# ScalarE's order in a two-stream attention loop: turned cross copies between the second counts, and one self exponential ahead of the turned self copies

**Trace summary.** One profiled execution on the slowest core, in us unless ns is written; L12 is line 12 of the kernel. 1 busy time (PEld: TensorE's weight loads), 2 busy tenths in 40 slices (PEclk: granted clock), 3 DMA queues, 4 the chain that ended last, 5 costly groups with the idle time before them and its releaser, 6 DMA issues.

```text
span 1984.9 us, 36191 instructions
## 1 busy us (share of the span) xinstructions
PE 1542.5 (78%) x9826; PEld 1052.6 (53%) x9826; DVE 1471.0 (74%) x3706; ACT 1506.8 (76%) x3759; POOL 304.4 (15%) x1060
## 2 busy tenths in 40 slices
PE   4566566666888888878888888888768989888991
PEld 2344343544455555545555555455435656556891
DVE  3888989888899999879889888798974323452525
ACT  4888878887899998878899988888955444554670
POOL 1111111111111111111111111111100000030116
PEclk8677778787899999979999999899879999999996
DMA  3000000000001000000010001000000024211334
GB/s 109 9 14 11 9 19 15 12 9 25 19 18 28 20 20 17 25 25 17 18 38 20 20 18 35 15 18 12 20 9 12 22 88 164 89 60 41 102 101 129
DMA packets 58210, 71.90 MB, mean 36 GB/s; under 512 B 6288, under 2 KB 51088, under 8 KB 57744
## 3 DMA queue, kind: packets, MB, share of 16 engines
q1 hardware_dynamic: 54928, 61.11, 10.1%
q0 software_dynamic: 3072, 8.39, 1.4%
HBM read 50.47 MB, written 19.01 MB: 35 GB/s over the span
## 4 chain that ended last, share of the span: by engine, by line
PE 34%; issue 23%; DVE 20%; ACT 16%; POOL 3%; DVEq 2%; DMA 1%; ACTq 0%; POOLq 0%; SPq 0%
PE sc L585 5%; PE bank_b L755 5%; PE bank_a L576 4%; PE ox_ps L599 4%; ACT side_unused L872 4%; PE pt L591 4%; DVE next L1100 3%; DVE ps_sb L1135 3%; DVE below L1089 3%; ACT s_sb L864 3%; PE sc L840 2%; DVE neg_max L1144 2%; ACT px_sb L895 2%; ACT side L876 2%; ACT ps_T L901 2%
## 5 line engine op out<-in xcount | busy, mean ns | idle before, releaser
L872 ACT ACTIVATE side_unused<-s_sb,neg_cut 128x512 bf16<-128x512 f32 x512 | 366.9, 741 | 2.1 <-POOL neg_cut L470 2.1
L1144 DVE TENSOR_REDUCE neg_max<-sc 128x1 f32<-128x512 f32 x256 | 163.9, 681 | 140.4 <-PE sc L585 140.4
L591 PE MATMUL pt<-ident,ps_sb 128*128 128x128 f32 x1024 | 154.1, 296 | 105.1 <-ACT px_T L907 59.6
L1135 DVE SCALAR_TENSOR_TENSOR ps_sb<-s_sb,found,ps_sb 128x512 f32<-128x512 f32 x256 | 181.4, 745 | 72.5 <-ACT ps_sb L885 37.9
L895 ACT ACTIVATE px_sb<-sc,neg_max 128x512 f32<-128x512 f32 x256 | 174.9, 696 | 60.6 <-DVE neg_max L1144 60.0
L864 ACT ACTIVATE s_sb<-sc 128x512 f32<-128x512 f32 x256 | 152.2, 610 | 88.2 <-PE sc L585 87.6
L591 PEld LDWEIGHTS pt<-ident,ps_sb 128*128 128x128 f32 x1024 | 120.2, 150 | 155.7 <-issue 95.7
L876 ACT ACTIVATE side<-s_sb,neg_cut 128x512 bf16<-128x512 f32 x256 | 185.0, 737 | 18.2 <-POOL neg_cut L454 18.0
L907 ACT COPY px_T<-pt 128x512 f32<-128x512 f32 x256 | 140.6, 609 | 64.2 <-PE pt L591 62.6
L885 ACT ACTIVATE ps_sb<-s_sb,neg_top 128x512 f32<-128x512 f32 x256 | 173.2, 739 | 0.0
L591 PE MATMUL pt<-ident,px_sb 128*128 128x128 f32 x1024 | 150.9, 290 | 26.6 <-ACT px_sb L895 19.5
(11 more groups left out here) (224 smaller groups left out, 3232.3 us busy)
## 6 DMA issues: line engine op xcount, KB each, us to landing
ws_pair<-w_self SPq DMA_DIRECT2D x96, 128.0 KB, 2.0
wx_pair<-w_cross SPq DMA_DIRECT2D x96, 128.0 KB, 2.0
x_pages<-blank SPq DMA_DIRECT2D x3, 1664.0 KB, 14.2
x_page<-x_pages SPq DMA_DIRECT2D x39, 128.0 KB, 2.1
y_rows<-y_page SPq DMA_DIRECT2D x39, 128.0 KB, 1.7
w_gu<-w_gate_up SPq DMA_DIRECT2D x8, 512.0 KB, 4.9
x_T<-xT SPq DMA_DIRECT2D x4, 512.0 KB, 3.9
x_res<-x SPq DMA_DIRECT2D x4, 512.0 KB, 4.1
```

Of the source, the lines that this page charges most:

```text
L591: last = nc.tensor.transpose(bank[:, c * P:(c + 1) * P], probs_tile[:, c * P:(c + 1) * P], ident[:])
L872: ins = nc.scalar.activation(side_unused[:, i, :], s_sb[:, j, i, :], ACT.Sign, bias=neg_cut[:, j, c, i:i + 1], scale=1.0, accum_out=sides[ ...
L1135: nc.vector.scalar_tensor_tensor(out=ps_sb[:, i, :], in0=s_sb[:, g % RING, i, :], scalar=found[:, g % RING, 1, i:i + 1], in1=ps_sb[:, i, : ...
L1144: nc.vector.tensor_reduce(neg_max[:, k:k + 1], sc[h][:], AX.X, ALU.max, negate=True).then_inc(max_ready, 1)
```

**Old kernel.**

- median of three runs: 1984.24 us
- profiled execution, its own time: 1986.69 us
- its span in the trace: 1984.9 us
- mean granted TensorE clock: 0.897
- busy: TensorE, VectorE, ScalarE, GpSimd: 1542.5, 1471.0, 1506.8, 304.4 us
- busy from 560 to 1400 us: the same four: 715.6, 734.2, 761.2, 130.3 us

**Reference program.**

```python
dots = einsum('bhid,bhjd->bhij', q, k) * scale
thresh = top_k(dots, 51)[0][..., -1:]
attn = softmax(where(dots >= thresh, dots, mask_value))
x = layernorm(x + (attn @ relu(v)) @ W_out.T + b_out)
...
x = layernorm(x + softmax(q_x @ k_x.T * scale_x) @ v_x @ w_o + b_o)
x = layernorm(x + experts(x))
```

**Patch.** In an iteration with a second count and a cross group, ScalarE's order was four counts, then the two copies of the turned cross tiles; it becomes two counts, the two copies, two counts. At the end of an iteration the first of the two exponentials of group p - 2 moves from behind the last two turned self copies of group p - 3 to a place in front of them. The number of instructions is the same.

```diff
                 if cut is not None:
-                    for i in range(GT):
-                        count(cut, 1, i)
+                    count(cut, 1, 0)
+                    count(cut, 1, 1)
                 if crossing is not None:
                     copy_turned_cross(2 * crossing)
+                if cut is not None:
+                    count(cut, 1, 2)
+                    count(cut, 1, 3)
...
                 if crossing is not None:
                     exp_cross(2 * crossing + 1, 0)
                     exp_cross(2 * crossing + 1, 1)
+                if soon is not None:
+                    exp_self(soon, 0)
                 if old is not None:
                     copy_turned_self(old, 2)
                     copy_turned_self(old, 3)
...
                 if soon is not None:
-                    exp_self(soon, 0)
                     exp_self(soon, 1)
```

**Estimate beforehand.** The prediction took ScalarE, nearly always busy, to close the loop where both streams run. Its terms, 18 us wait for the cut - 6 us mask + 5 us self copies = 17 us slower, gave 2001 us, range 1984 to 2019.

**After the run.** The kernel now needs 2.3% more time.

The kernel after takes 2029.96 us (median of 4 runs, 2027.88 to 2030.52) against 1984.32 us (4 runs): ratio 1.0233, 95% interval 1.0215 to 1.0250, so 45.6 us slower. The profiled execution took 2030.12 us, its span is 2028.3 us.

What follows compares the result with a forecast made beforehand.

Steps and rivals of the forecast that it cites:

- The copies had covered GpSimd's move of the cut: Before the third counts: ScalarE now waits for the moved cut, 0.75 us in each of 40 iterations, 30 us.
- a later wait of ScalarE for row maxima absorbs 12 us: Behind the wait for the cut: in about 16 iterations ScalarE waited for maxima anyway, absorbing some 12 us, leaving 18 us.
- TensorE's earlier start only turns into a later wait: Cross copies come about 1.4 us earlier; TensorE's 51.7 us wait for them mostly becomes a wait for second cross exponentials.
- The second edit brings VectorE's mask forward: Exponential ahead of turned self copies: mask about 1 us earlier, 6 us gained; later self copies cost 5 us.
- The forecast of 17 us: Whole kernel slower: 18 us of ScalarE's wait, less 6 us for the mask, plus 5 us for delayed self copies.

**Why the prediction was wrong.**

The main cause: bringing the cross copies forward opened a wait of ScalarE for GpSimd's moved cut, 28 us over the 40 iterations, of which some 25 us or more count, and joined two short waits of TensorE into a long one, behind which its clock often falls to half, worth about 16 to 18 us. With the cross copies alone moved, 42.6 of the 45.6 us were lost. With twelve products that nothing needs filling TensorE's long wait in 28 iterations, so that its clock stayed up more often, and ScalarE's wait left in, 27.7 us remained (ratio 1.0141). With GpSimd moving the cut in two halves, so that ScalarE did not wait, and TensorE's waits left joined, 16.2 us remained (1.0080). Together these are 43.9 us; the two parts overlap a little, as ScalarE's wait also lengthens TensorE's.

- *The copies had covered GpSimd's move of the cut; 40 iterations at 0.75 us give 30 us of wait.* Right in total: the trace after shows 28.3 us, though not 0.75 us each, but 0.95 us in even and 0.46 in odd iterations.
- *In 16 iterations a later wait of ScalarE for row maxima absorbs 12 us.* Wrong: about 3 us were absorbed. With the needless products 25.8 us of the 28.3 us still stood in the loop. That run also lost 10 us less of clock time than the kernel before, but in the 21 iterations in which neither lost any, it was the same: 12.7 us for 14.1 us of wait. Seven of the 16 waits for maxima were under 0.4 us, too short to take up 0.75 us; the forecast counted waits without looking at their lengths. Where the wait was absorbed, it was mostly the 0.46 us in odd iterations in which no output tile is computed.
- *TensorE's earlier start only turns into a later wait.* This is the step that failed most: the forecast put its cost at nothing. The time did come back as a wait: TensorE's wait for the exponentials rose from 38.9 to 95.6 us. But it was not neutral. In iteration 53 two waits of 1.57 and 0.83 us became 0.17 and 2.80 us, the granted clock behind them went from 1.00 to 0.50 (2.4 to 1.2 GHz), and the transposes there took 1.95 us instead of 1.09. The needless products in that wait brought back 18 us (1.0233 to 1.0141).
- *The second edit brings VectorE's mask forward and nets about 1 us of gain.* Wrong in sign, small in size: with the exponential alone moved the kernel took 4.65 us more (ratio 1.0025, 1.0015 to 1.0036). Nothing was to be gained, as the mask was not waiting for the exponential: its waits were 30.6 us before and 30.6 us after. The trace named ScalarE as releaser of 0.97 us of idle time in iteration 53, but with the exponential ended 1.84 us ahead of it the mask still started 0.97 us behind the operation that writes the flag which VectorE reads and branches on. Where most of the 4.65 us lie stays open.

The forecast of 17 us was short by 28.6 us. By these figures, as an estimate, 16 to 18 us of that are TensorE's clock, about 9 us the wait that was not absorbed (12 forecast, 3 found), and up to 5.6 us the second edit.

On the clock the Trainium skill, "TensorE: Matmul & The Clock Gate", section "What's actually happening", has two states, 1.2 and 2.4 GHz, the lower one after idleness; the rows agree (0.50 and 1.00). Its section "Terms" puts the penalty at the throttled time times (1 - K/N), where K/N is the granted share of the clock. An estimate by that page, from the granted clock, is that the loop loses 86.5 us in the kernel after, 51.4 before and 41.5 with the products in 28 iterations. From the first to the last of these 45 us should have come back; 18 us did, the products' own cost included, so the measurement decides for less than half. A slow stretch need not cost its full length: with one added wait that held TensorE's transposes back, the loop was 13.9 us faster, though the clock time lost was nearly the same (80.2 us), and one slow stretch stood where no wait followed it.

**What to carry to other kernels.**

Before you move work out of a gap, ask what the gap hid: here two copies, 1.06 us together, covered another engine's answer, and the price of uncovering it could be read from the stage where nothing covers it (18.0 us in 24 iterations). Before you count on a later wait to absorb a delay, look at how long that wait is each time. Idle time of an engine off the critical path is not always free to rearrange: behind two short waits TensorE kept its clock, behind one long one it often did not, so look at the granted clock behind each wait as well as at the wait. And check a releaser that a profile infers: if the named operation ended well before the wait did, moving it forward gains nothing.

**What was not expected of the hardware.**

The length of one idle stretch did not settle whether the clock fell. In one execution of the kernel after, TensorE waited 2.80 us for the second cross exponentials in iterations 37, 43, 53 and 59: behind it the transposes took 1.97 and 1.95 us in 37 and 53, at a granted clock of 0.50, and 1.12 and 1.11 us in 43 and 59, at 1.00. The first two compute an output tile of the self-attention and the last two one of the cross-attention, so the work ahead of the wait is not the same. Behind 2.23 us it held in iteration 53 with the cut moved in halves, and behind 2.15 us it fell in iteration 48 with the added wait that held TensorE's transposes back. Nor were the falls the same from one order to the next: in the interval from p = 43 to p = 44, with the same 0.46 us of ScalarE's wait, the kernel after lost no clock time and took 24.03 us, and the kernel with the cross copies alone moved lost about 3.4 us of it and took 26.95 us.
